# Weight pieces of an expert layer that land in the place of their low parts instead of in six rotating slots

### What is the reference?

```python
def _L0_ffn_ref(hidden_states, gate_w, w_gate, w_up, w_down):
    TOP_K = 8
    B, S, D = hidden_states.shape
    E = gate_w.shape[0]
    x = hidden_states.reshape(-1, D)
    logits = x.astype(jnp.float32) @ gate_w.astype(jnp.float32).T
    scores = jax.nn.softmax(logits, axis=-1)
    topk_w, topk_ids = jax.lax.top_k(scores, TOP_K)
    topk_w = topk_w / (topk_w.sum(axis=-1, keepdims=True) + 1e-20)
    flat_ids = topk_ids.reshape(-1)
    sort_idx = jnp.argsort(flat_ids)
    sorted_tokens = x[sort_idx // TOP_K]
    group_sizes = jnp.zeros((E,), jnp.int32).at[flat_ids].add(1)
    g = jax.lax.ragged_dot(sorted_tokens, jnp.swapaxes(w_gate, 1, 2), group_sizes)
    u = jax.lax.ragged_dot(sorted_tokens, jnp.swapaxes(w_up, 1, 2), group_sizes)
    h = jax.nn.silu(g) * u
    out = jax.lax.ragged_dot(h, jnp.swapaxes(w_down, 1, 2), group_sizes)
    unsorted = jnp.zeros_like(out).at[sort_idx].set(out)
    y = (unsorted.reshape(B * S, TOP_K, D) * topk_w[..., None]).sum(axis=1)
    return y.reshape(B, S, D)
...
xn = _layernorm(x, axis=-1)
x = x + _L0_gnn_ref(xn, edge_index, ...) + _L0_mix_ref(xn[None], L0_mix_w_qkv, L0_mix_w_out, L0_mix_b_out)[0]
x = x + _L0_ffn_ref(_layernorm(x, axis=-1)[None], L0_ffn_gate_w, L0_ffn_w_gate, L0_ffn_w_up, L0_ffn_w_down)[0]
return x
```

### What does the change do?

Pieces 0 to 5 keep a slot each of their own (the six of `late`). Pieces 6 to 17 land in the place in `wlo` where their low part will be, and VectorE subtracts in place. So a slot of pieces 0 to 5 can be loaded for the expert after next as soon as the piece's low part is made, while pieces 6 to 17 can be loaded only when TensorE has read the low parts of the present expert for the last time: 6 and 7 after the second gate/up third of its last block, 8 to 11 after the third, 12 to 17 after the down product. The loads of both kinds are issued from one queue in the order that `replace` gives. For the first expert all 18 pieces are issued at once during the routing. Each piece has a semaphore of its own.

```diff
--- before.py
+++ after.py
@@ -198,6 +198,8 @@
     m.den = m.ekey[:, :, :].rearrange("p a b -> p (a b)")[:, 0:418]
     m.h = sb("h", [P, T, DB])
     m.raw = [late[:, i * PIECE:(i + 1) * PIECE] for i in range(RAW)]
+    m.landing = m.raw + [nc.alloc_sbuf_tensor_at(f"landing{q}", [P, PIECE], F32, offset=arena_at + 4 * (WCOLS + q * PIECE))[:, :]
+                         for q in range(RAW, PIECES)]
     at = RAW * PIECE
     m.xg = late[:, at:at + D]
     m.ex = late[:, at + D:at + D + F]
@@ -262,7 +264,7 @@
         xn2 = nc.dram_tensor("xn2", [N + PADROWS, D], F32, kind="Internal").ap()
         tabd = nc.dram_tensor("tabd", [2 * P, 2], I32, kind="Internal").ap()
         w = Names()
-        w.raw_in = [ctx.enter_context(nc.semaphore(f"raw_in{i}")) for i in range(RAW)]
+        w.raw_in = [ctx.enter_context(nc.semaphore(f"raw_in{i}")) for i in range(PIECES)]
         w.w1_in, w.w2_in, w.rows_in, w.cols_in, w.gatew_in, w.made = (
             ctx.enter_context(nc.semaphore(n)) for n in ("w1_in", "w2_in", "rows_in", "cols_in", "gatew_in", "made"))
         normalise(nc, m, w, x, cols, rows, w1, w2)
@@ -1341,8 +1343,8 @@
 
         @block.sync
         def _(sp):
-            for q in range(RAW):
-                sp.dma_start(m.raw[q], weights[0, q]).then_inc(w.raw_in[q], 16)
+            for q in range(PIECES):
+                sp.dma_start(m.landing[q], weights[0, q]).then_inc(w.raw_in[q], 16)
             sp.wait_ge(tabled, 2)
             for h in range(2):
                 sp.dma_start(tabd[h * P:(h + 1) * P, :], m.tabp[:, h, :]).then_inc(tab_out, 16)
@@ -1373,14 +1375,35 @@
 
         @block.sync
         def _(sp):
-            for q in range(RAW, PIECES):
-                sp.wait_ge(lo_done, q - RAW + 1)
-                sp.dma_start(m.raw[q % RAW], weights[0, q]).then_inc(w.raw_in[q % RAW], 16)
-            with sp.Fori(1, E) as e:
-                for q in range(PIECES):
-                    sp.wait_ge(lo_done, e * PIECES + (q - RAW + 1))
-                    sp.dma_start(m.raw[q % RAW], weights[bass.ds(e, 1), q].rearrange("o p n -> (o p) n")
-                                 ).then_inc(w.raw_in[q % RAW], 16)
+            def load(e, pieces):
+                for q in pieces:
+                    sp.dma_start(m.landing[q], weights[bass.ds(e, 1), q].rearrange("o p n -> (o p) n")
+                                 ).then_inc(w.raw_in[q], 16)
+
+            def ahead(e, pieces):
+                for q in pieces:
+                    sp.wait_ge(lo_done, e * PIECES - (PIECES - q - 1))
+                    load(e, (q,))
+
+            def replace(e, more):
+                last = sp.value_load(m.nbi[0:1, 3, bass.ds(e, 1)], min_val=0, max_val=MAXB)
+                sp.wait_ge(gu_done, last * THIRDS + 2)
+                load(e + 1, range(RAW, 2 * TPC))
+                if more:
+                    ahead(e + 2, range(TPC))
+                sp.wait_ge(gu_done, last * THIRDS + 3)
+                load(e + 1, range(2 * TPC, GUP))
+                if more:
+                    ahead(e + 2, range(TPC, RAW))
+                sp.wait_ge(down_done, last + 1)
+                load(e + 1, range(GUP, PIECES))
+
+            for q in range(RAW):
+                sp.wait_ge(lo_done, q + 1)
+                sp.dma_start(m.landing[q], weights[1, q]).then_inc(w.raw_in[q], 16)
+            with sp.Fori(0, E - 2) as e:
+                replace(e, True)
+            replace(E - 2, False)
 
         @block.tensor
         def _(pe):
@@ -1462,8 +1485,8 @@
 
             def high(e, *pieces):
                 for q in pieces:
-                    act.wait_ge(w.raw_in[q % RAW], e * (16 * PIECES // RAW) + 16 * (q // RAW) + 16)
-                    nc.scalar.activation(piece(m.whi, q), m.raw[q % RAW], ACT.Copy).then_inc(hi_done, 1)
+                    act.wait_ge(w.raw_in[q], e * 16 + 16)
+                    nc.scalar.activation(piece(m.whi, q), m.landing[q], ACT.Copy).then_inc(hi_done, 1)
 
             def keep_x(b):
                 act.wait_ge(x_turned, b + 1)
@@ -1539,7 +1562,7 @@
             def low(e, *pieces):
                 for q in pieces:
                     dve.wait_ge(hi_done, e * PIECES + q + 1)
-                    nc.vector.tensor_tensor(piece(m.wlo, q), m.raw[q % RAW], piece(m.whi, q).bitcast(F32),
+                    nc.vector.tensor_tensor(piece(m.wlo, q), m.landing[q], piece(m.whi, q).bitcast(F32),
                                             ALU.subtract).then_inc(lo_done, 1)
 
             def one_hot(b):
```

### What does the profiler show before the change?

How to read it: one execution, slowest core, us unless ns; L and a number is a source line. 1 busy time by engine, 2 the same in 40 slices (tenths; PEclk the granted TensorE clock), 3 DMA queues, 4 the chain that set the end, 5 groups by cost and what they waited for, 6 DMA issues and landing times.

```text
span 4191.8 us, 61860 instructions
## 1 busy us (share of the span) xinstructions
PE 3903.0 (93%) x19097; PEld 3097.8 (74%) x19098; DVE 2589.1 (62%) x3861; ACT 1784.3 (43%) x2835; POOL 615.5 (15%) x1116
## 2 busy tenths in 40 slices
PE   5899996879948999999999999999999999999999
PEld 4688884544427878787887888878888778777877
DVE  5377674235665765766557555776557466777673
ACT  4211111110014554655546444665446355666563
POOL 0000000000002222122112221222222112221221
PEclk8999998989969999999999999999999999999999
DMA  2001001012126875868668666887668578888884
GB/s 80 28 24 29 21 23 46 0 34 93 61 79 211 276 248 175 287 223 281 204 209 294 217 217 205 286 294 228 218 216 267 167 246 282 279 294 294 276 294 117
DMA packets 216775, 767.46 MB, mean 183 GB/s; under 512 B 23922, under 2 KB 27370, under 8 KB 216562
## 3 DMA queue, kind: packets, MB, share of 16 engines
q1 hardware_dynamic: 184158, 648.15, 43.0%
q0 software_dynamic: 32544, 118.38, 12.5%
HBM read 699.05 MB, written 67.39 MB: 183 GB/s over the span
## 4 chain that ended last, share of the span: by engine, by line
issue 41%; DMA 18%; POOL 6%; POOLq 5%
DMA out<-late,idx 18%; POOL late L1640 3%; POOLq L1639 2%; POOL meta L1632 2%; POOL meta L1634 1%; POOLq L1635 1%; POOLq L1631 1%; POOLq L1660 1%; POOLq L1629 1%; POOL meta L1628 0%; POOLq L1653 0%; POOLq L1658 0%; POOLq L1663 0%; POOLq L1656 0%; POOL wpart L1626 0%
## 5 line engine op out<-in xcount | busy, mean ns | idle before, releaser
L1402 PE MATMUL ps<-whi,xT 128*128 128x512 f32 x5136 | 1629.2, 392 | 2.1 <-DVE xT L1558 2.1
L1542 DVE TENSOR_TENSOR wlo<-late,whi 128x1024 fp32r<-128x1024 f32 x1152 | 1348.4, 1220 | 159.8 <-ACT whi L1466 157.4
L1466 ACT ACTIVATE whi<-late 128x1024 fp32r<-128x1024 f32 x1152 | 1152.2, 1059 | 376.3 <-DMA late<-in_weights 201.1
L1402 PEld LDWEIGHTS ps<-whi,xT 128*128 128x128 f32 x5136 | 965.5, 188 | 201.8 <-issue 2.5
L1402 PE MATMUL ps<-wlo,xT 128*128 128x512 f32 x2568 | 1000.5, 390 | 0.0
L1421 PE MATMUL ps<-whi,hxT 128*128 128x512 f32 x2568 | 689.9, 398 | 0.0
L1566 DVE TENSOR_TENSOR late<-ps,late 128x256 f32<-128x256 f32 x321 | 134.9, 422 | 699.6 <-ACT late L1480 652.7
L1402 PEld LDWEIGHTS ps<-wlo,xT 128*128 128x128 f32 x2568 | 483.3, 188 | 97.2
L1421 PEld LDWEIGHTS ps<-whi,hxT 128*128 128x128 f32 x2568 | 466.4, 188 | 86.7
L1480 ACT ACTIVATE late<-ps 128x256 f32<-128x256 f32 x321 | 122.5, 382 | 597.6 <-PE ps L1402 590.9
L1421 PE MATMUL ps<-wlo,hxT 128*128 128x512 f32 x1284 | 345.3, 391 | 0.0
(11 more groups left out here) (252 smaller groups left out, 3940.2 us busy)
## 6 DMA issues: line engine op xcount, KB each, us to landing
late<-in_weights SPq DMA_DIRECT2D x1152, 512.0 KB, 5.5
arena<-in_wqkv SPq DMA_DIRECT2D x48, 256.0 KB, 2.7
arena<-in_x POOLq DMA_DIRECT2D x10, 500.0 KB, 9.3
out<-arena SPq DMA_DIRECT2D x10, 500.0 KB
xn<-arena SPq DMA_DIRECT2D x10, 500.0 KB
arena<-in_wout SPq DMA_DIRECT2D x1, 4096.0 KB, 21.0
late<-in_rows SPq DMA_DIRECT2D x1, 2800.0 KB
arena<-in_x SPq DMA_DIRECT2D x6, 448.0 KB
```

What stands on the lines that cost most here:

```text
L1402: mm = nc.tensor.matmul(m.ps[:, i, :], m.xT[a][:, c, :], m.third[i][b][:, c, :], start=(c == 0 and (a, b) == PARTS[0]), stop=(c == DC - 1 ...
L1466: nc.scalar.activation(piece(m.whi, q), m.raw[q % RAW], ACT.Copy).then_inc(hi_done, 1)
L1542: nc.vector.tensor_tensor(piece(m.wlo, q), m.raw[q % RAW], piece(m.whi, q).bitcast(F32), ALU.subtract).then_inc(lo_done, 1)
```

### How fast was the old version?

| what | value |
| --- | --- |
| median of 3 runs | 4192.21 us (4191.2 to 4193.42) |
| the profiled execution | 4193.64 us, its span 4191.8 us |
| busy: TensorE, VectorE, ScalarE, GpSimd | 93%, 62%, 43%, 15% of the span |
| expert layer | from about 1250 us to the end |
| weight pieces | 1152 transfers of 512 KB |

### Faster or slower?

Run time went up by 10.9%.

The changed kernel takes 4649.7 us (median of 3 runs, 4647.68 to 4655.23), before 4192.21 us: a ratio of 1.1094, 95% interval 1.1069 to 1.1119. It is slower by 457 us, and the time lies above the predicted range.

A forecast was written before the change was run, and what follows sets the result against it. The prediction took TensorE to set the pace over the experts. Stalls of 6 us in 63 changes of expert, 380 us, less 70 us, made about 310 us slower: 4500 us, range 4360 to 4630, chance of slower 0.89.

The forecast's parts named there:

- TensorE bounds the expert layer, so the gain is at most some 60 us: Over the experts TensorE is busy 489.95 of 500 us; old waits total 63.4 us, so earlier weights gain at most some 60.
- The second wait: At a change of expert, the last piece lands near 3615; hidden values come at 3618.5, wanted at 3616: about 2.5 us.
- first wait: In the down product: piece 9, eighth in the queue, is converted by 3602 ahead of the hidden copy: about 3.5 us.
- 6 us in each change of expert, nearer 4 where the expert has one block: Both stalls make 6 us in each of 63 changes, 380 us; experts of one block lose nearer 4 us.
- Less 70 us for old waits and experts of one block, about 310 us in all: From 380 us, 70 us come off for one-block experts and the partly included 63 us of old waits: about 310 us slower.
- The queue's order matters: In the one load queue, six pieces of the expert after stand between urgent ones; piece 9, eighth, lands near 3599.7.
- A small predicted gain at the first expert: At the first expert, its earlier loads were to gain 1 to 3 us.

### Why was the prediction right in direction and too small in size?

The main cause of the 457 us: the last six of the next expert's 18 weight pieces are asked for only when the down product has ended, since they land where that product reads. Six transfers and six conversions then stand in front of the output copies and the next Silu, and TensorE, in order, waits at the turn of the hidden values (their transposition, itself a product) at each of the 63 changes of expert. Waits make 310 of the 457 us, and 147 us are products that took longer at the lower clock behind them. With only the early pieces, those of the expert after next, moved to the end of the queue the kernel took 4530.65 us; with the last six pieces also put into the six slots that the first six use, and asked for as soon as the first six are split, it took 4218.95 us, against 4195 us before the change.

What held:

- *TensorE bounds the expert layer, so the gain is at most some 60 us.* The old waits were 63.4 us in all, and no run was faster than the kernel before; none tried how much of them can be gained.
- *The second wait lies at the turn after the second third.* It was predicted at about 2.5 us and measured at 4.4 us on average (280.3 us in 63). The hidden values came 15.5 us behind the end of the down product on average, behind 11.0 us of products; the prediction's times make 13.7 and 11.2. One slip in it: it let the last six pieces be asked for at the down product's old end, and not 3.5 us later, where its own first wait puts the end.
- *The first wait lies in the down product.* It was predicted at about 3.5 us and measured at 1.8 us on average (93.4 us in 52 changes of expert). In the change shown, pieces 8 and 9 were converted by 14.6 us behind the end of the second third, not 16.3. The two errors nearly cancel: 373.7 us of waits were measured, 380 us predicted. That is luck, since the second wait does not depend on the first: with the early pieces last in the queue the first went and the second stayed at 278.2 us.
- *6 us in each change of expert, nearer 4 where the expert has one block.* Behind the 28 experts of one block the two waits were 5.1 us together on average, behind the others 6.6 us.
- *Less 70 us for old waits and experts of one block, about 310 us in all.* The waits grew by 217 + 93 = 310 us. That it comes out so exactly is luck too. By its own 6 and 4 us, 35 and 28 changes make 322 us of waits where 374 were measured, and that leaves 12 of the 70 us for old waits, which were 63.4.
- *The queue's order matters.* It does, for 119 us: with the early pieces behind the urgent ones the kernel took 4530.65 us instead of 4649.7, and the down product's wait fell from 93.4 to 0.2 us. The trace of the changed kernel shows the same: of four pieces asked for at 3947.46, behind four early ones, the first was converted from 3953.95 on. The Trainium skill states in "DMA: Bandwidth & Descriptors", section "Queues, rings and completion order", that on each DMA engine descriptors are consumed in ring order; this trace agrees.

What failed: the sum took the waits alone, as if TensorE went on at full clock behind them; the time that its products lose at the lower clock was put at nothing, without a reason. The missing term is 147 us: TensorE was busy for 4050.4 us instead of 3903.0 with the same instructions. In one change of expert it stood for 4.83 us, and then the granted clock was 0.50 for about 3.5 us, a pair of products taking 1.05 us instead of 0.62. Over the expert layer the clock was at 0.50 for 317 us, before for 3.4 us; half of the difference, 157 us, is an estimate of what that costs if TensorE works all through it. With 14 products, their result thrown away, added in front of the turn at each of these waits, the gate and up products fell from 2763.2 to 2644.0 us, and the kernel took 4589.99 us. It had done 213 us more work than the same kernel without the added products, which took 4649.29 us. The prediction's 4500 us plus 147 us is 4647 us, and 4649.7 us was measured. That there is such a term could be seen in the trace of the kernel before, though not its size, as no wait of TensorE between 1290 and 4180 us was longer than 2.5 us there, and the clock fell only once. Its timeline has the first pairs of the first expert, behind a stretch in which TensorE had hardly worked, and its granted clock there:

```profile
1270.40 1.05 PE L1402 MATMUL ps<-whi,xT 128*128 128x512 f32 x2
```

```profile
1230.00:1290.00 60.00, 22.82 (x107) 18.32 (x108) 41.57 (x71) 21.74 (x27) 9.14 (x15) 0.63 0.50 176
```

A pair takes 1.05 us there too, against 0.62 us at full clock later in the same block.

The Trainium skill has the same mechanism in "TensorE: Matmul & The Clock Gate", section "What's actually happening": the lower clock is the default, and activity lifts it. Its section "HAM oscillation — how this bites in real kernels" tells of a loop whose wait for data puts TensorE back to the lower clock each time round, and there the penalty is half of the time spent at it. This case agrees: about 3.5 us at half clock behind the wait of 4.83 us are 1.8 us lost, and 147 us over 63 changes are 2.3 us each.

What the rival explanations were worth: transfers into the half of the arena that holds the low parts, which TensorE reads, cost nothing that these runs show. With the same late requests and nothing landing there the kernel before took 4569.05 us with TensorE busy for 4051.5 us.

A small predicted gain at the first expert was there: its first output copies begin at 1293.81 us instead of 1299.59, 5.8 us earlier (predicted 1 to 3), with all 18 of its pieces requested while the tokens were still being sorted to experts. The first change of expert took it back.

What stays open: with the last six pieces in the slots of the first six the kernel was still slower than before by a ratio of 1.0051. Its profile puts 10 us more on the turn's wait, 2 us on the down product's and 17.5 us on TensorE's busy time; which of the still late pieces 6 to 11 brings which of these was not tried. Nor was it tried why some waits of 2 to 3 us are followed by the lower clock and others are not.

### What carries over to other kernels?

Memory that frees late is not free memory: a buffer that a consumer reads to the end of a stage can take the next stage's data only after it, and the whole latency of transfer and preparation then lies in the gap. Before moving a landing place, write down for each transfer when its slot frees, when its data are wanted, and what stands in front of it in the queue and behind it on the in-order engines. When the sum is a wait of TensorE repeated once a loop, look at the granted clock behind waits of that length in a trace that has them, and add what it costs: here 147 us on 310 us of waits. The length counts: waits of 4.4 us on average nearly all had a stretch at half clock (60 of 63), waits of 1.8 us on average 10 of 52.

### What did the runs show that was not expected?

- The clock made a third of the loss: 147 of 457 us. With each wait at the turn filled with 14 products whose result is thrown away, the kernel had 213 us more work on TensorE and was 59 us faster. Where the added products stand the half clock nearly went, but part of it came back at the waits in the down product (26 of 62 with a stretch at 0.50, 13 of 50 without the added products).
- The half-clock stretch follows the wait. With the turn of the first third of the hidden values moved behind the third gate and up third (4409.93 us), the gate and up products were down at 1605.7 + 1000.0 us, from 1712.6 + 1042.1, but the turns of x took 135.6 us instead of 112.9 and the down products 738.8 + 369.3 us, against 689.9 + 345.3 before the change.
- Taking away one wait uncovered another on the same engine: moving the turn by 5.5 us of work removed 34 of the 63 waits, and 28 of the other 29 were waits for the second third, one in each expert of one block (109.5 us in 29, 3.8 us each).
